# Embedding bag on one core: counts packed two to a PSUM word, int16 evictions, 20 counted and 12 gathered features

### What does this kernel compute?

```
emb    = flat[ids + feature * 12500]          # 512 x 32 x 20 x 64
mask   = arange(20) < lengths[..., None]
pooled = einsum('bfle,bfl->bfe', emb, mask)   # sum of the valid rows
out    = nan_to_num(pooled.reshape(512, 32 * 64))
```

### What was edited?

Counted features become 20 and gathered ones 12 (48 tiles of 128 bags for 56). The one-hot over (j, bag) is multiplied by 1 in the lower partitions and 256 in the upper ones, so one matmul over all 128 partitions leaves `count_low + 256 * count_high` in a PSUM word. Two groups go to the two banks of a PSUM set, and ScalarE evicts both at once to int16; the two bytes of a word are read back as two fp8 numbers (unit 2^-6), with every second byte as the weights of a product matmul. A half now has 22 evictions (1 + 21) for 43, and `counted` rises once for each. The single group without a partner is the last one, of 4 bags. The sums are multiplied by 2^6 for 2, and they are stored with 8 DMAs a feature for 1, since the bags lie in another order.

```diff
-M = 18
+M = 20
...
-BESIDE = 2
+PAIRS = PER_CHUNK // 2
...
-        counts = [w[:].bitcast(F8).rearrange("p (j b) -> p j b", b=PADDED) for w in count_words]
+        words = [w[:].bitcast(I16).rearrange("p (j w) -> p j w", w=HALF // 2) for w in count_words]
+        counts = [w[:].bitcast(F8).rearrange("p (j w x) -> p j w x", w=HALF // 2, x=2) for w in count_words]
...
-            def save_counts(f, h, c, i):
-                g = PER_CHUNK * c + (i + 1)
-                act.wait_ge(counted, group(f, h, c, i) + 1)
-                dst = counts[h][:, :, g * GROUP:(g + 1) * GROUP].rearrange("p j (t b) -> p j t b", t=2)
-                src = pair(h, i)[:, :, 0:WIDE].rearrange("p t (j b) -> p j t b", b=TRIO)
-                nc.scalar.activation(dst, src, ACT.Copy, scale=HALVED, saturate=False).then_inc(counts_saved, 1)
+            def save_counts(f, h, c, q):
+                act.wait_ge(counted, eviction(f, h, c, q) + 1)
+                if q < 0:
+                    dst = words[h][:, :, LAST * TRIO:LAST * TRIO + LAST_WORDS]
+                    src = pair(h, c, q)[:, 0, 0:WIDE].rearrange("p (j b) -> p j b", b=TRIO)[:, :, 0:LAST_WORDS]
+                else:
+                    g = lookup_group(c, 2 * q)
+                    dst = words[h][:, :, g * TRIO:(g + 2) * TRIO].rearrange("p j (t b) -> p j t b", t=2)
+                    src = pair(h, c, q)[:, :, 0:WIDE].rearrange("p t (j b) -> p j t b", b=TRIO)
+                nc.scalar.activation(dst, src, ACT.Copy).then_inc(counts_saved, 1)
...
-                for t in range(2):
-                    last = nc.tensor.matmul(pair(h, i)[:, t, 0:WIDE], onehot_p[64 * t:64 * t + 64, s, k, :, x],
-                                            onehot_j[64 * t:64 * t + 64, s, i + 1, 0:WIDE], start=True, stop=True)
+                for x in range(1 if q < 0 else 2):
+                    i = -1 if q < 0 else 2 * q + x
+                    pe.wait_ge(onehots_ready, group(f, h, c, i) + 1)
+                    s = onehot_set(h, c, i)
+                    k, side = buffer_p(i)
+                    last = nc.tensor.matmul(pair(h, c, q)[:, x, 0:WIDE], onehot_p[:, s, k, :, side],
+                                            onehot_j[:, s, i + 1, 0:WIDE], start=True, stop=True)
                 last.then_inc(counted, 1)
...
-                                                counts[h][:, j, k * P:(k + 1) * P], parts[:, :, j, :, 1],
+                                                counts[h][:, j, :, k], parts[:, :, j, :, 1],
...
-                nc.vector.tensor_scalar(onehot_j[:, s, i + 1, :], ramp[:, 2 * P:], j_of[:, n:n + 1], None,
-                                        ALU.is_equal).then_inc(onehots_ready, 1)
+                nc.vector.tensor_scalar(onehot_j[:, s, i + 1, :], ramp[:, 2 * P:], j_of[:, n:n + 1], worth[:, 0:1],
+                                        ALU.is_equal, ALU.mult).then_inc(onehots_ready, 1)
```

More of the change, by code:

```diff
@@ L51 @@
 MAGIC = 12582912.0
-HALVED = 0.5
+BYTE_UNIT = 2.0 ** -6
+UPPER = 256.0
 ALU = mybir.AluOpType
@@ L59 @@
 F8 = mybir.dt.float8e3
+I16 = mybir.dt.int16
 I32 = mybir.dt.int32
@@ L85, in build_embedding_bag @@
     CE = JC * E
-    PADDED = GROUPS * GROUP
     HALVES = M * 2
@@ L89, in build_embedding_bag @@
     P_COLUMNS = GROUPS + 1
+    LAST = GROUPS - 1
+    EVICTIONS = 1 + CHUNKS * PAIRS
+    LAST_BAGS = HALF - LAST * GROUP
+    LAST_WORDS = LAST_BAGS // 2
     BODIES = TILES // BUFFERS
@@ L92, in build_embedding_bag @@
     assert TILES % BUFFERS == 0 and BUFFERS % 2 == 0 and BODIES > 1
-    assert J % CHUNKS == 0 and PADDED >= HALF and PER_CHUNK % SETS == 0 and PER_CHUNK % BESIDE == 0
-    assert STAGES % AHEAD == 0 and P_COLUMNS % 2 == 0 and L * HALVED <= 15.5
+    assert J % CHUNKS == 0 and GROUPS * GROUP >= HALF and PER_CHUNK % 2 == 0 and CHUNKS * PER_CHUNK == LAST
+    assert STAGES % AHEAD == 0 and P_COLUMNS % 2 == 0 and L < 32 and LAST_BAGS == 4 and 2 * EVICTIONS % SETS == 2
     assert TRIO * L <= 64 and WIDE <= 512 and HALF == 2 * P and 2 * PARTS * E <= 512
@@ L99, in build_embedding_bag @@
     sorted_records = nc.dram_tensor("sorted_records", (RANKS, RECORD), I32, kind="Internal").ap()
-    counted_rows = out_counted.rearrange("(m p) n -> p m n", p=P)
+    counted_bags = out_counted.rearrange("(h b) n -> h b n", h=2)
+    counted_rows = counted_bags[:, 0:LAST * GROUP].rearrange("h (g x s) n -> g s h x n", x=2, s=TRIO)
+    STORES = 2 * TRIO + LAST_WORDS
     added_at = {}
@@ L118, in sem @@
             return ctx.enter_context(nc.semaphore(name))
-        count_words = [sb(f"counts{h}", [P, J * PADDED // 4], I32) for h in range(2)]
-        counts = [w[:].bitcast(F8).rearrange("p (j b) -> p j b", b=PADDED) for w in count_words]
+        count_words = [sb(f"counts{h}", [P, J * HALF // 4], I32) for h in range(2)]
+        words = [w[:].bitcast(I16).rearrange("p (j w) -> p j w", w=HALF // 2) for w in count_words]
+        counts = [w[:].bitcast(F8).rearrange("p (j w x) -> p j w x", w=HALF // 2, x=2) for w in count_words]
         table = sb("table", [P, PARTS, J * E], F32)
-        onehot_p = sb("onehot_p", [P, AHEAD, PER_CHUNK // 2 + 1, P, 2], BF16)
+        onehot_p = sb("onehot_p", [P, AHEAD, PAIRS + 1, P, 2], BF16)
         onehot_j = sb("onehot_j", [P, AHEAD, PER_CHUNK + 1, ROOM], BF16)
@@ L127, in build_embedding_bag @@
         place = sb("place", [P, 2], F32)
+        worth = sb("worth", [P, 2], F16)
+        back_a_slot = sb("back_a_slot", [P, 1], F32)
+        lane = sb("lane", [P, 1], I32)
         p_of = sb("p_of", [P, HALVES, P_COLUMNS], F16)
@@ L131, in build_embedding_bag @@
         pooled = sb("pooled", [P, BLOCKS * E], F32)
+        pooled_rows = pooled[:].rearrange("p (h x e) -> p h x e", h=2, x=2)
         row_now = sb("row_now", [P, BUFFERS, RECORD], I32)
@@ L201, in build_embedding_bag @@
         sums_read = sem("sums_read")
-        pooled_doubled = sem("pooled_doubled")
+        pooled_scaled = sem("pooled_scaled")
         clean_step = sem("clean_step")
@@ L221, in group, with eviction, eviction_at, lookup_group @@
             return f * (2 * GROUPS) + c * PER_CHUNK + (h * GROUPS + i + 1)
-        def group_at(stage, i):
-            return group(stage // STAGES, stage // CHUNKS % 2, stage % CHUNKS, i)
+        def eviction(f, h, c, q):
+            return f * (2 * EVICTIONS) + c * PAIRS + (h * EVICTIONS + q + 1)
+        def eviction_at(stage, q):
+            return eviction(stage // STAGES, stage // CHUNKS % 2, stage % CHUNKS, q)
+        def lookup_group(c, i):
+            return LAST if i < 0 else c * PER_CHUNK + i
         def onehot_set(h, c, i):
@@ L233, in buffer_p, with pair @@
             return (0, 0) if i < 0 else (1 + i // 2, i % 2)
-        def pair(h, i):
-            return pairs[(h + i + 1) % SETS]
+        def pair(h, c, q):
+            return pairs[(h * EVICTIONS + c * PAIRS + q + 1) % SETS]
         def sorted_tile(t):
@@ L272, in store @@
                 sp.wait_ge(pooled_ready, f + 1)
-                sp.dma_start(counted_rows[:, :, f * E:(f + 1) * E],
-                             pooled[:].rearrange("p (m e) -> p m e", e=E)).then_inc(pooled_stored, 16)
+                for s in range(TRIO):
+                    for h in range(2):
+                        sp.dma_start(counted_rows[:, s, h, :, f * E:(f + 1) * E],
+                                     pooled_rows[s:LAST * TRIO:TRIO, h]).then_inc(pooled_stored, 16)
+                for w, there in enumerate((slice(LAST * GROUP, HALF, 3), slice(LAST * GROUP + 1, HALF - 1))):
+                    sp.dma_start(counted_bags[:, there, f * E:(f + 1) * E],
+                                 pooled_rows[LAST * TRIO + w:LAST * TRIO + w + 1]).then_inc(pooled_stored, 16)
             def fill_zeros(t):
@@ L315, in _ @@
             store(M - 1)
-            sp.wait_ge(pooled_stored, 16 * M)
+            sp.wait_ge(pooled_stored, 16 * STORES * M)
         @block.gpsimd
@@ L324, in _ @@
                 (records[:, :, L], [[P, TILES]], 0, 1),
+                (lane[:], [[1, 1]], 0, 1),
             ) + tuple(
@@ L394, in _, with count @@
                     for c in range(CHUNKS):
-                        for i in range(PER_CHUNK):
-                            save_counts(f, h, c, i)
+                        for q in range(PAIRS):
+                            save_counts(f, h, c, q)
         @block.tensor
         def _(pe):
[L400 to L404, removed]
+            def count(f, h, c, q):
+                n = eviction(f, h, c, q)
+                free = n - (SETS - 2 if h == 0 and c == 0 and q < 1 else SETS - 1)
                 if not known(free, 1):
                     pe.wait_ge(counts_saved, free)
-                s = onehot_set(h, c, i)
-                k, x = buffer_p(i)
-                for t in range(2):
-                    last = nc.tensor.matmul(pair(h, i)[:, t, 0:WIDE], onehot_p[64 * t:64 * t + 64, s, k, :, x],
-                                            onehot_j[64 * t:64 * t + 64, s, i + 1, 0:WIDE], start=True, stop=True)
```

(54 more changed lines are left out.)

### What did one profiled run look like?

One profiled execution on the slowest core, in us unless ns is written; L12 is line 12 of the kernel. 1 busy time (PEld: TensorE's weight loads), 2 busy tenths in 40 slices (PEclk: granted clock), 3 DMA queues, 4 the chain that ended last, 5 costly groups with the idle time before them and its releaser, 6 DMA issues.

```text
span 1780.5 us, 30293 instructions
## 1 busy us (share of the span) xinstructions
PE 1105.9 (62%) x10155; PEld 738.5 (41%) x10155; DVE 983.4 (55%) x3014; ACT 999.1 (56%) x1549; POOL 737.1 (41%) x705
## 2 busy tenths in 40 slices
PE   3367108692772917658478395583847739475898
PEld 1244005361541615435245263352624426243567
DVE  9446006582571916547267275473736629264795
ACT  5266008592762917548367284573836638364895
POOL 5713770417154171441554517344272442554010
PEclk9778558796885958878678597786967869687899
DMA  3302111131220313122223122131312213221220
GB/s 130 126 14 78 24 25 52 53 121 43 62 94 22 118 40 101 40 83 74 57 79 94 53 79 85 37 105 48 108 42 80 77 37 105 55 80 58 68 76 10
DMA packets 67936, 121.55 MB, mean 68 GB/s; under 512 B 32689, under 2 KB 34454, under 8 KB 67856
## 3 DMA queue, kind: packets, MB, share of 16 engines
q1 hardware_dynamic: 44640, 99.21, 17.3%
q0 software_dynamic: 22016, 20.93, 5.2%
q10 hardware_dynamic: 1200, 0.67, 0.1%
HBM read 79.67 MB, written 4.80 MB: 47 GB/s over the span
## 4 chain that ended last, share of the span: by engine, by line
PE 33%; another core or an unknown queue 30%; DVE 20%; ACT 10%; issue 4%; DMA 2%; DVEq 0%; ACTq 0%
PE sums L420 22%; PE pairs L410 11%; ACT counts L389 10%; DVE onehot_j L582 6%; DVE onehot_p L580 3%; DVE gathered L644 3%; DVE table L596 3%; DVE table L604 3%; DMA table<-tables 2%; DVE pooled L624 0%; DVE is_nan L614 0%; DVE onehot_j L568 0%; DVE onehot_p L566 0%; DVEq L642 0%
## 5 line engine op out<-in xcount | busy, mean ns | idle before, releaser
L389 ACT ACTIVATE counts<-pairs 128x588 fp8e3<-128x588 f32 x1548 | 997.8, 731 | 757.4 <-remote 542.0
L350 POOL DMA_INDIRECT rows<-tables,row_now x576 | 600.2, 1042 | 580.8 <-issue 580.8
L420 PE MATMUL sums<-table,counts 128*128 128x192 bf16 x7056 | 811.8, 265 | 0.4 <-ACT counts L389 0.4
L410 PE MATMUL pairs<-onehot_j,onehot_p 64*128 64x294 bf16 x3096 | 391.6, 315 | 661.8 <-ACT counts L389 407.1
L420 PEld LDWEIGHTS sums<-table,counts 128*128 128x128 fp8e3 x7056 | 615.9, 103 | 184.4 <-issue 162.9
L580 DVE TENSOR_TENSOR onehot_p<-ramp,p_of 128x256 bf16<-128x256 f16 x756 | 215.8, 285 | 707.9 <-remote 496.8
L410 PEld LDWEIGHTS pairs<-onehot_j,onehot_p 64*128 64x128 bf16 x3096 | 122.4, 96 | 845.0 <-issue 488.0
L582 DVE TENSOR_SCALAR onehot_j<-ramp,j_of 128x296 bf16<-128x296 f16 x1512 | 397.5, 295 | 0.0
L360 POOL DMA_INDIRECT out_gathered<-gathered,place_now x56 | 70.7, 1263 | 413.7 <-DVE gathered L617 400.9
L596 DVE TENSOR_TENSOR table<-table 128x448 f32<-128x448 f32 (+1 forms) x180 | 143.5, 797 | 36.4 <-DMA table<-tables 36.3
L604 DVE TENSOR_TENSOR table<-table 128x448 f32<-128x448 f32 (+1 forms) x180 | 143.6, 798 | 0.0
(11 more groups left out here) (46 smaller groups left out, 42.8 us busy)
## 6 DMA issues: line engine op xcount, KB each, us to landing
table<-tables SPq DMA_DIRECT2D x126, 448.0 KB
rows<-zeros SPq DMA_DIRECT2D x56, 640.0 KB
rows<-tables,row_now POOLq DMA_INDIRECT x576
out_counted<-pooled SPq DMA_DIRECT2D x18, 128.0 KB
sorted_records<-records,rank POOLq DMA_INDIRECT x56
row_now<-sorted_records SPq DMA_DIRECT2D x56, 10.5 KB
out_gathered<-gathered,place_now POOLq DMA_INDIRECT x56
rows<-lookup_ids SPq DMA_DIRECT2D x1, 731.0 KB, 7.6
```

Of the source, the lines that this page charges most:

```text
L350: nc.gpsimd.indirect_dma_start(out=rows[:, k, l * E:(l + 1) * E], out_offset=None, in_=table_rows, in_offset=bass.IndirectOffsetOnAxis(ap= ...
L389: nc.scalar.activation(dst, src, ACT.Copy, scale=HALVED, saturate=False).then_inc(counts_saved, 1)
L410: last = nc.tensor.matmul(pair(h, i)[:, t, 0:WIDE], onehot_p[64 * t:64 * t + 64, s, k, :, x], onehot_j[64 * t:64 * t + 64, s, i + 1, 0:WID ...
L420: last = nc.tensor.matmul(sums[h][:, k * PARTS * E:(k + 1) * PARTS * E], counts[h][:, j, k * P:(k + 1) * P], parts[:, :, j, :, 1], start=( ...
```

### How fast was the old version?

| what | before |
|---|---|
| time, median of 3 (lowest to highest) | 1767.29 us (1754.38 to 1782.81) |
| profiled execution: time / span | 1782.26 us / 1780.5 us |
| TensorE clock granted, mean | 0.778 |
| PE busy | 1105.9 us, 62% |
| VectorE (DVE) busy | 983.4 us, 55% |
| ScalarE (ACT) busy | 999.1 us, 56% |
| GpSimd (POOL) busy | 737.1 us, 41% |
| chain that ended last | PE 33%, another core or an unknown queue 30%, DVE 20%, ACT 10% |

### What did the forecast say?

It took the kernel as bound by TensorE's work and ScalarE's evictions (1.31 us a block), plus pauses of all engines beside gathers; 60 us startup + 1190 us phases + 350 us pauses = 1600 us, range 1500 to 1705 us.

### Did it help?

New time over old: 0.9211, so faster.

| what | before | after |
|---|---|---|
| median, us (runs) | 1774.43 (10) | 1629.81 (10) |
| lowest to highest, us | 1754.38 to 1787.60 | 1620.66 to 1648.64 |
| ratio after / before, 95% interval | | 0.9211 (0.9168 to 0.9255) |
| profiled execution: time / span, us | 1782.26 / 1780.5 | 1625.71 / 1624.0 |
| TensorE clock granted, mean | 0.778 | 0.822 |

The account below looks back on a forecast made before the run.

Parts of the forecast that it names:

- The pauses come from the gathers, and fewer gathers shorten them: All three engines pause while GpSimd issues gathers; 48 gathered tiles for 56 leave about 494 gathers of 576, or 640 us.
- A late signal carries twice the work, so work goes on faster beside gathers and the loss falls to 350 us: TensorE's delayed signals to ScalarE and VectorE: pace beside gathers rises to 45%, loss falls from 460 to 350 us.
- Without that effect the pauses cost 460 us: Beside about 494 gathers (640 us), at the old loss of 72%, pauses cost 460 us; total then 1710 us.
- A phase outside the pauses takes 58 us for 64: Undisturbed count phase: ScalarE drops out as a limit, a block takes some 1.2 us, VectorE close behind at 52 us a feature.
- The shorter phase and two features more cancel (1190 us for 1185), and the gain is in the pauses: Counting: 20.5 phases make 1190 us, against 18.5 x 64 = 1185 us before, so only the pauses beside gathers give gain.
- The way to the other side: VectorE's one-hot or the product's weight load loses its fast form; one-hots add 170 us, reaching 1880 us; slower 0.06.

### Why was the prediction right, and where it wasn't?

The prediction was 1600 us (1500 to 1705); the kernel took 1629.8 us, 0.921 of the 1774.4 us before. The direction and the size of the gain held, but the closeness is luck: the sum was 60 us of start, 1190 us of counting and 350 us of pauses, and the trace of the kernel after divides its 1624 us into about 60, 992 and 572 us, two misses of some 200 us that cancel.

The main cause of the gain is the packing, and not the move of two features: with packing alone, 18 features counted as before, the kernel took 0.931 of the time before; with two more features counted and nothing packed it took 1.001. One part of what packing does is shown: it makes a block of two groups on TensorE shorter, 1.31 to 1.11 us where no pause falls, and when each counting matmul of the packed kernel was done twice (1.36 us a block), 42% of the packing's gain was lost. The other 58% isn't traced to one cause. Fewer signals and evictions aren't it (0.927 for 0.921 when they were put back); the halved work of ScalarE, 1.29 us a block before and 0.66 us after, is an open candidate that no run put back in full.

- *The pauses come from the gathers, and fewer gathers shorten them.* Right. With tiles one lookup deep, 56 gathers for 576, the kernel before took 1121 us for 1739, that is 1.19 us for each gather left out.
- *A late signal carries twice the work, so work goes on faster beside gathers and the loss falls to 350 us.* The signals are late, as was forecast: a counting matmul of the kernel after is recorded 38 us before the eviction that waited for it. But that twice the work for each signal shortens the pauses failed. Paused time was 1.18 us for each gather before and 1.16 us after, 572 us in all. With a signal and an eviction for each group put back, the ratio was 0.927 for 0.921; with room for four groups in place of six it was 0.921. What a gather costs in the end did fall, from 1.19 us to 0.94 us for each one left out, but because the changed kernel is the slower one when the gathers are gone (1186 us for 1121).
- *Without that effect the pauses cost 460 us.* Mis-sized: the loss was taken from one wait of the profile, 542 us for 576 gathers; with all late evictions of over 0.5 us added it is 679 us before and 572 us after.
- *A phase outside the pauses takes 58 us for 64.* Mis-sized the other way, and this made up for the last two. A phase is the counting of one feature with the products of the one before; 18 features make about 18.5, 20 make 20.5. With 60 us of start and the paused time taken off, the kernel before has (1780 - 60 - 679) / 18.5 = 56.3 us a phase and the kernel after (1624 - 60 - 572) / 20.5 = 48.4 us. The 64 us for the kernel before were not read from its rows either, which had given some 60 us in the same prediction. The gain is real only beside pauses: with the gathers cut, the packed kernel with 18 counted features took 1121.5 us and the unpacked one 1121.2 us, since VectorE was the limit (94% busy). That VectorE has slack in each pause, and that TensorE's shorter block comes through there, fits these times, but wasn't tested by itself.
- *The shorter phase and two features more cancel (1190 us for 1185), and the gain is in the pauses.* The other way round: the counting went from 18.5 x 56.3 = 1042 us to 992 us although there is more of it, and the fewer gathers of the move just paid for its two features (1.001 with the move alone). On top of the packing the move was worth about 0.010 of the time before, which is near the noise.
- *The way to the other side.* A part of it came. The one-hot with two scalars took 352 ns for 295, and with one scalar (the output is then wrong in the packed bags) the ratio was 0.899 for 0.921, some 40 us; it wasn't enough to turn the result. Every second byte as weights cost nothing (101 ns a load, 103 before).

### What carries over to other kernels?

Stretches in which all engines stand still can change which of them is the limit of the whole: a saving that shows nothing while VectorE is the limit paid beside such pauses, it seems because VectorE has slack there. Leaving out the disturber shows how large the pauses are, but a gain has to be measured with it in place, since here it was nothing to 28 us without gathers and 120 us with them. And where two engines tie (about 1.3 us a block on TensorE and on ScalarE), a change that relieves both isn't explained until the work of each has been put back in full: here TensorE's was, and gave 42%; ScalarE's was not.

### What did the runs show of the hardware?

- While GpSimd issues indirect gathers, one each 1.3 us, signals from TensorE come late at times: by the order of the evictions, the one that waited began up to 61 us after the recorded end of its counting matmul in the kernel before and 57 us in the kernel after, but at most 21 and 10 us in the same kernels with tiles one lookup deep, whose paused time was 69 and 45 us in all. The paused time depends little on signals or PSUM sets: 1.10 us for each gather with a signal for each group, 1.21 us with two sets, 1.16 us for the change as it is. What in a gather causes it was not tried. The Trainium skill, SBUF — State Buffer, Who interferes with whom, says, of the ports to SBUF, that TensorE and ScalarE never wait on anyone; no run here shows whether a port has a part in these delays.
- A record's time alone doesn't tell when a matmul was done; the start of the eviction that waited for it does. In the kernel after 121 steps between one record of TensorE (weight load or matmul) and the next are 0.68 to 0.72 us and 72 are 1.36 to 1.44 us; with tiles one lookup deep 13 and none. The kernel before has 5 and 4 such steps and the packed kernel with two PSUM sets 4 and 3, with the same pauses: their records run ahead at the normal step, and the signal comes late all the same.
- Half-height and full-height matmuls in turn leave 0.16 and 0.24 us at the changes, 0.40 us of a 1.31 us block, in which no weights are loaded.
- A tensor-scalar of 296 fp16 values takes 352 ns with two operations and two per-partition scalars, 295 ns with one of each.
- An eviction of 294 columns (676 ns mean record) is recorded hardly shorter than one of 588 (654 ns); the busy time for each is 922.3 / 1720 = 0.54 us against 567.5 / 880 = 0.64 us.
